# Delta-rule solve of a hybrid network: inverse and scan in 32x32 tiles, each level of the inverse in two halves

### Which function is being tuned?

```
T = jnp.where(tri, 0.0, -(kb @ k.T))           # per chunk and head, strictly lower
for i in range(1, chunk):
    T[i, :] += T[i, :] @ T                     # with the line below: inverse of (I - T)
T = T + I
u, w = T @ v, T @ kb
def step(S, (qi, ki, ui, wi)):                 # 16 chunks, one after the other
    attn = jnp.where(fmask, 0.0, qi @ ki.T)
    u2 = ui - wi @ S
    oi = qi @ S + attn @ u2
    return S + ki.T @ u2, oi
fs, fl = fir(v, fir_short), fir(v, fir_long)   # 3 and 31 taps, beside the solve
```

### What was edited?

Spread operands, their zeroing at the start and the copies into them go. Every product of the inverse and the scan is made of multiplications with 32x32 weights in the four diagonal (or, for the products with the values and keys, all) tiles of the array. A level runs in two halves of tokens with a PSUM bank each; VectorE copies the first `y`, ScalarE the second; X is turned by VectorE instead of TensorE. Own scores move behind level 2, and gather in one bank instead of four. The multiplications with zeros in the solve go, from the levels and the scan. VectorE takes seven filter taps instead of eight. The outputs are copied once, by VectorE, instead of by four copies. The diff, without the tables of signal counts:

```diff
-TURN, PAIR, UPDATE, STATE_TERM, HEADS = 0, 1, 7, 6, 2
-TURNED_GRAM = (0, 1, 6, 7)
+GRAM, TURNED_GRAM, VALUES_BANKS, KEYS_BANKS = (2, 3, 4, 5), (0, 1, 6, 7), (0, 1, 2, 3), (4, 5, 6, 7)
+UPDATES, PAIRS, SCORES, SPARE, KEYS_TOKENS, VALUES_TOKENS = (0, 4), (1, 3), 2, 5, 6, 7
...
-OWN_TAPS = 8
+OWN_TAPS = 7
...
-        XT = A.take(NT, CHUNKS, CHUNK)
-        spread_X = A.take(NT, DH, CHUNKS, CHUNK)
-        spread_Y = A.take(NT, CHUNKS, DH, CHUNK // 2)
-        turned_X = spread_Y.rearrange("p t c h k -> p (t c h k)")[:, 0:L]
-        spread_w = A.take(NC, DH, CHUNK)
-        spread_k = A.take(NC, DH, DK)
+        Y = A.take(NT, DH, CHUNK // 2)
+        XT = A.take(NT, DH, CHUNK)
+        w_T = A.take(L)
+        keys_turned = A.take(NC, DK)
...
-            return ap.rearrange("p (a b k) -> p a b k", a=NC, k=1 << n)
+            return ap.rearrange("p (a b k) -> p a b k", b=CHUNK >> n + 1, k=1 << n)
...
-                            m = mm(banks[r, HEADS + n, tok], k_T[r, tok], q_T[r, tok])
+                            m = mm(banks[r, SCORES, tok], k_T[r, tok], q_T[r, tok])
                     m.then_inc(sig["at_ready"], 1)
 
-                def turn_X():
-                    for t in range(NT):
-                        m = pe.transpose(banks[:, TURN, t * P:(t + 1) * P], X[:, t, :, :].rearrange("p h k -> p (h k)"), ident[:, :])
-                    m.then_inc(sig["xt_ready"], 1)
-
-                grams(range(HEADS, HEADS + DH), kb_T, k_T)
+                def level(n):
+
+                    half = CHUNK // 2
+                    for x in range(2):
+                        pe.wait_ge(*due("xa_ready", 1 if n == 1 else 2 * n - 2 + x))
+                        if x == 0:
+                            pe.wait_ge(*due("joined", n))
+                        for a in range(NC // 2):
+                            for c in range(CHUNKS):
+                                r, at = rows_of(c), x * NC // 2 + a
+                                m = mm(banks[r, PAIRS[x], a * half:(a + 1) * half], gram_joins[r, n - 1, at * CHUNK:(at + 1) * CHUNK],
+                                       upper(tiles_X[r, at:at + 1, :], n))
+                        m.then_inc(sig["y_ready"], 1)
+                    for x in range(2):
+                        if x == 0:
+                            pe.wait_ge(*due("yb_dve", n))
+                        else:
+                            pe.wait_ge(*due("yb_act", n))
+                        pe.wait_ge(*due("xt_done", 2 * n - 1 + x))
+                        for a in range(NC // 2):
+                            for c in range(CHUNKS):
+                                r, at = rows_of(c), x * NC // 2 + a
+                                m = mm(banks[r, UPDATES[x], a * half:(a + 1) * half], tiles_XT[r, at, :], tiles_Y[r, at, :])
+                        m.then_inc(sig["z_ready"], 1)
+
+                grams(GRAM, kb_T, k_T)
                 pe.wait_ge(*due("qk_done", 3))
                 grams(TURNED_GRAM, k_T, kb_T)
                 pe.wait_ge(*due("xa_ready", 1))
                 pe.wait_ge(*due("gram_done", 2))
-                turn_X()
+                level(1)
                 pe.wait_ge(*due("qk_done", 4))
-                for src, bank in ((kb_T, STATE_TERM), (vb_T, UPDATE)):
+                for src, bank in ((kb_T, KEYS_TOKENS), (vb_T, VALUES_TOKENS)):
                     for t in range(NT):
                         m = pe.transpose(banks[:, bank, t * P:(t + 1) * P], src[:, t * P:(t + 1) * P], ident[:, :])
                     m.then_inc(sig["tok_ready"], 1)
+                level(2)
                 own_scores()
-                for n in range(1, LEVELS + 1):
-                    half = CHUNK // 2
-                    pe.wait_ge(*due("xb_ready", 4 * n))
-                    pe.wait_ge(*due("joined", n))
-                    for t in range(NT):
-                        for x in range(DH):
-                            m = mm(banks[rows_of(x), PAIR, t * CHUNKS * half:(t + 1) * CHUNKS * half],
-                                   gram_joins[:, n - 1, (t * DH + x) * CHUNK:(t * DH + x + 1) * CHUNK],
-                                   upper(spread_X[:, t, x, :, :], n))
-                    m.then_inc(sig["y_ready"], 1)
-                    if n > 1:
-                        fill(1, banks[:, STATE_TERM, :])
-                    pe.wait_ge(*due("yb_ready", 4 * n))
-                    pe.wait_ge(*due("xt_done", n))
-                    if n == 1:
-                        pe.wait_ge(*due("tok_done", 2))
-                    for t in range(NT):
+                level(3)
+                level(4)
+                pe.wait_ge(*due("xt_done", 2 * (LEVELS + 1)))
+                pe.wait_ge(*due("tok_done", 2))
+                pe.wait_ge(*due("at_done", 1))
+                for t in range(NT):
+                    for n in range(DH):
                         for c in range(CHUNKS):
-                            m = mm(banks[rows_of(c), UPDATE, t * DH * half:(t + 1) * DH * half], XT[:, t, c, :],
-                                   spread_Y[:, t, c, :, :].rearrange("p h k -> p (h k)"))
-                    m.then_inc(sig["z_ready"], 1)
-                    fill(2, banks[:, STATE_TERM, :])
-                    if n < LEVELS:
-                        pe.wait_ge(*due("xa_ready", n + 1))
-                        turn_X()
-                pe.wait_ge(*due("xb_ready", 4 * (LEVELS + 1)))
-                for src, bank in ((vb_tok, UPDATE), (kb_tok, PAIR)):
-                    for t in range(NT):
-                        for x in range(DH):
-                            m = mm(banks[rows_of(x), bank, t * P:(t + 1) * P], src[:, t, rows_of(x)],
-                                   spread_X[:, t, x, :, :].rearrange("p c k -> p (c k)"))
-                    m.then_inc(sig["wu_ready"], 1)
+                            r = rows_of(c)
+                            m = mm(banks[rows_of(n), VALUES_BANKS[c], t * CHUNK:(t + 1) * CHUNK], XT[r, t, n, :], vb_tok[r, t, rows_of(n)])
+                m.then_inc(sig["wu_ready"], 1)
+                for t in range(NT):
+                    for n in range(DH):
+                        for c in range(CHUNKS):
+                            r = rows_of(c)
+                            m = mm(banks[rows_of(n), KEYS_BANKS[c], t * CHUNK:(t + 1) * CHUNK], kb_tok[r, t, rows_of(n)], XT[r, t, n, :])
+                m.then_inc(sig["wu_ready"], 1)
 
                 def outputs(c):
 
@@ -1363,34 +1369,35 @@
                     if c:
                         for n in range(DH):
                             r = rows_of(n)
-                            mm(banks[r, HEADS + n, tok], states[r, c, :], q_T[r, tok], start=False, stop=False)
+                            mm(banks[r, OUTPUTS, tok], states[r, c, :], q_T[r, tok], start=False, stop=False)
                     for n in range(DH):
                         r = rows_of(n)
-                        m = mm(banks[r, HEADS + n, tok], u2[r, c, :], within[r, c, :], start=(c == 0), stop=(c == NC - 1))
+                        m = mm(banks[r, OUTPUTS, tok], u2[r, c, :], within[r, c, :], start=(c == 0), stop=(c == NC - 1))
                     return m
 
-                pe.wait_ge(*due("kb_done", 4))
+                pe.wait_ge(*due("keys_turned", 1))
                 for c in range(NC):
                     if c == 0:
                         pe.wait_ge(*due("ub_ready", 1))
                     else:
                         if c == 1:
-                            pe.wait_ge(*due("wb_ready", 4))
+                            pe.wait_ge(*due("wb_ready", 1))
                         pe.wait_ge(*due("S_ready", c))
                         at = (c % 2) * DK
-                        mm(banks[:, STATE_TERM, at:at + DK], spread_w[:, c, :, :].rearrange("p h k -> p (h k)"), states[:, c, :])\
-                            .then_inc(sig["ws_ready"], 1)
-                        stay_warm(banks[:, PAIR, :], STEP_WARM)
+                        for n in range(DH):
+                            r = rows_of(n)
+                            m = mm(banks[r, STATE_TERM, at:at + DK], w_T[r, c * CHUNK:(c + 1) * CHUNK], states[r, c, :])
+                        m.then_inc(sig["ws_ready"], 1)
                         pe.wait_ge(*due("u2_ready", c))
                     if c < NC - 1:
-                        mm(banks[:, TURN, 0:DK], spread_k[:, c, :, :].rearrange("p h k -> p (h k)"), u2[:, c, :], start=(c == 0),
-                           stop=False).then_inc(sig["su_ready"], 1)
+                        for n in range(DH):
+                            r = rows_of(n)
+                            m = mm(banks[r, STATE, 0:DK], keys_turned[r, c, :], u2[r, c, :], start=(c == 0), stop=False)
+                        m.then_inc(sig["su_ready"], 1)
                     if c >= BEHIND:
                         if c == BEHIND:
                             pe.wait_ge(*due("at_masked", 1))
                         outputs(c - BEHIND)
-                    elif 1 <= c < NC - 1:
```

(170 more changed lines are left out.)

### Where does the old version spend its time?

How to read it: one execution, slowest core, us unless ns; L and a number is a source line. 1 busy time by engine, 2 the same in 40 slices (tenths; PEclk the granted TensorE clock), 3 DMA queues, 4 the chain that set the end, 5 groups by cost and what they waited for, 6 DMA issues and landing times.

```text
span 866.9 us, 10625 instructions; the slowest of 8 cores (857.9 to 866.9 us)
## 1 busy us (share of the span) xinstructions
PE 764.2 (88%) x4171; PEld 390.7 (45%) x4171; DVE 431.7 (50%) x857; ACT 329.9 (38%) x500; POOL 103.0 (12%) x127
## 2 busy tenths in 40 slices
PE   5668897999989899979997979998999897789998
PEld 2546453444443456535443335754444355533443
DVE  3682333688245376349762635534433358634332
ACT  3556311446630345424664216435022355431121
POOL 2157430100000100000000001002000223100000
PEclk9585666999979799999999989989999989789999
DMA  2008900000000000000000020000000000000000
GB/s 59 3 3 231 294 1 1 0 1 1 1 0 1 0 1 2 1 1 1 1 1 0 1 82 16 1 2 0 0 1 0 1 0 2 1 1 0 0 1 12
DMA packets 9974, 15.65 MB, mean 18 GB/s; under 512 B 3970, under 2 KB 6788, under 8 KB 9412
## 3 DMA queue, kind: packets, MB, share of 16 engines
q1 hardware_dynamic: 9924, 14.97, 6.0%
HBM read 14.70 MB, written 0.26 MB: 17 GB/s over the span
## 4 chain that ended last, share of the span: by engine, by line
PE 70%; DVE 15%; ACT 6%; issue 6%; POOL 1%; POOLq 0%; DMA 0%; ACTq 0%; DVEq 0%; SPq 0%; PEldq 0%
PE banks L661 65%; DVE work L1622 5%; ACT L2081 3%; ACT work L2081 2%; ACT delta L2081 1%; PE banks L696 1%; PE banks L805 1%; POOL kept L2485 1%; DVE hT L1500 1%; ACT sq L2081 1%; PE banks L765 1%; PE banks L811 1%; PE banks L681 0%; POOLq L623 0%; DMA ident<-in_ident 0%
## 5 line engine op out<-in xcount | busy, mean ns | idle before, releaser
L2081 ACT ACTIVATE work<-banks 128x512 f32<-128x512 f32 (+8 forms) x261 | 172.7, 681 | 278.9 <-PE banks L661 272.0
L661 PE MATMUL banks<-work,weights 128*128 128x512 f32 (+1 forms) x432 | 211.3, 617 | 7.5 <-DVE work L1832 2.3
L661 PEld LDWEIGHTS banks<-work,weights 128*128 128x128 f32 (+1 forms) x432 | 81.0, 197 | 105.3 <-issue 88.4
L1622 DVE TENSOR_REDUCE work<-banks 128x1 f32<-128x512 f32 (+3 forms) x192 | 113.2, 620 | 28.7 <-PE banks L661 27.5
L661 PE MATMUL banks<-km,qs 128*128 128x512 f32 (+5 forms) x224 | 94.4, 447 | 7.9 <-DVE work L1622 2.7
L1890 DVE TENSOR_TENSOR work<-work,banks 128x512 f32<-128x512 f32 x64 | 44.0, 687 | 100.6 <-ACT work L2081 76.9
L661 PE MATMUL banks<-hT,weights 128*128 128x512 f32 x156 | 79.3, 615 | 3.4 <-ACT work L2081 2.4
L661 PE MATMUL banks<-delta 32*32 32x32 f32 (+7 forms) x1072 | 60.8, 272 | 20.1 <-ACT delta L2081 8.0
L661 PE MATMUL banks<-qa,km 128*128 128x512 f32 (+5 forms) x256 | 71.1, 370 | 0.6 <-DVE qa L1708 0.2
L661 PE MATMUL banks<-zeros_b 128*128 128x512 bf16 (+2 forms) x273 | 71.5, 355 | 0.0
L661 PEld LDWEIGHTS banks<-km,qs 128*128 128x128 f32 x224 | 41.3, 189 | 52.0 <-DVE work L1622 34.6
(11 more groups left out here) (278 smaller groups left out, 794.9 us busy)
## 6 DMA issues: line engine op xcount, KB each, us to landing
weights<-in_mo_gate SPq DMA_DIRECT2D x1, 2048.0 KB
weights<-in_mo_up SPq DMA_DIRECT2D x1, 2048.0 KB
weights<-in_mo_down SPq DMA_DIRECT2D x1, 2048.0 KB, 7.7
weights<-in_ff_w SPq DMA_DIRECT2D x1, 1024.0 KB
delta<-in_band_qk SPq DMA_DIRECT2D x1, 320.0 KB
delta<-in_band_kq SPq DMA_DIRECT2D x1, 320.0 KB
xT<-in_x SPq DMA_DIRECT2D x1, 256.0 KB, 2.7
weights<-in_win_weight SPq DMA_DIRECT2D x1, 256.0 KB
```

The costliest lines, as they stand in the source:

```text
L661: return pe.matmul(o, lhsT, rhs, start=start, stop=stop, skip_group_check=True)
L1622: dve.tensor_reduce(mx[:, g % 2, n:n + 1], s1[:, i % 2, 0:e - a], AX.X, ALU.max)\
L2081: return act.activation(o, i, fn, **k)
```

### What were the times without the change?

| | |
|---|---|
| time, median of 3 runs (lowest to highest) | 868.85 us (868.35 to 871.65) |
| profiled execution: its time, its span | 868.72 us, 866.9 us |
| spans of the 8 cores | 857.9 to 866.9 us |
| busy share PE, DVE, ACT, POOL | 88%, 50%, 38%, 12% |
| granted clock of TensorE, mean of the slowest core | 0.907 |
| granted clock 33 to 39, 39 to 45, 45 to 61, 61 to 66, 66 to 96 us | 0.50, 0.65, 0.98, 0.50, 0.50 |
| VectorE busy 45 to 61, 66 to 96 us | 14.73, 7.03 us |
| GpSimd busy 66 to 96 us | 20.04 us |

### What was predicted before the run?

The prediction took the chain of waits in the delta stage's solve, not the busy share, as the bound. Scan -6, output copy -0.7 and inverse +1.2 gave -5.5 us, so 863.5 us, range 858.5 to 869.5.

### Faster or slower?

Run time went up by 0.77%.

| | before | after |
|---|---|---|
| time, median of 7 runs each | 869.31 us | 877.18 us |
| ratio, 95% interval | | 1.0077 (1.0048 to 1.0106) |
| profiled execution: its time, its span | 868.72, 866.9 us | 873.15, 871.4 us |
| instructions, slowest core | 10,625 | 12,772 |
| mean granted clock, slowest core | 0.907 | 0.898 |

The change made the kernel slower by 0.77%. One of the seven runs of each kernel fell in a slower state of the chip (890.48 and 898.51 us), and the ratio leaves it out. The inverse, not the scan, lost the time: 39.05 to 80.10 us where it was 39.14 to 66.31, 13.9 us more. From the first copy of the state to the last subtraction the scan gained 6.8 us. The other cores show the same: the median of the eight went from 26.8 to 40.1 us for the inverse (first join to first copy of the state) and from 26.3 to 19.8 us for the scan.

The account below looks back on a forecast made before the run.

Parts of the forecast that it names:

- the price of a small multiplication in the inverse: Inverse: 1,408 records at 15 to 18 ns, 21 to 25 us; scan begins near 67.5 us, about 1 us later.
- The strongest way to a slower time: Levels of the inverse: 25 ns a record, inverse 10 us longer, scan gives back 6, 872 us; chance of slower 0.14.
- The scan: Scan: a half step takes 0.66 to 0.77 us instead of 0.92; over 30, 4.5 to 8 us less, middle 6.
- The single output copy: End of the scan: one output copy in place of two saves 0.7 us.
- dropping the multiplications with zeros: Solve: losing this warming costs little, as the clock was at 0.50 through the scan already; no size in us given.
- tail of 14 additions: GpSimd beside the scan: 19.59 us, ending near 88.5, just ahead of the scan's end near 89.5, capping further gain.

### Why was the prediction wrong?

The forecast was 863.5 us, 5.5 faster, within 858.5 to 869.5; the kernel takes 877.18 against 869.31 and is slower.

**The step that failed is the price of a small multiplication in the inverse.** The forecast took 15 ns a record (a float32 multiplication of a 32x32 tile shows as two records, one for each pass) from one dense run of 147 records (2.20 us), set 15 to 18 ns for 1,408 records, and put the start of the scan at 67.5 us, 1 us later than before. It started at 80.10 us. (Its own 25 to 29 us behind 39.8 have their middle at 66.8; that slip is small beside the miss.) Within a burst the 15 ns held: 1.90 us for 128. But a dense burst ended after 128 records, with close to 2 us of idle behind it, so that the mean was 3.85 us / 128 = 30 ns. These waits, which no semaphore explains, came to 16.1 us between 39 and 82 us; without them the scan would have started near 64 us, an estimate (80.10 less 16.1). The sample was shorter than two batches and came after other work, during which instructions may have piled up; that was not tried. The kernel before had the sign too, and it was passed over. In its timeline of TensorE 1.82 us of "issue" stand between the 160th and the 161st record of the products of keys with keys:

```profile
33.51 1.86 PE L661 MATMUL banks<-delta 32*32 32x32 f32 x160 [1.60 <-DVE delta L1933]
37.20 1.21 PE L661 MATMUL banks<-delta 32*32 32x32 f32 x96 [1.82 <-issue]
```

**The main cause is the instruction supply of TensorE.** Its instructions came in batches of 256, one each 3.85 us, and the inverse in small tiles has too many of them. From the first join, which starts the inverse, to the copy of w, which ends it, the changed kernel needs 40.9 us. With 256 tiny multiplications with zeros (512 instructions) more it needed 48.4, with 13.8 us of wide multiplications with zeros and only 64 instructions more 42.3, and with each multiplication in one pass in place of two (1,280 instructions fewer, the same tiles, the same clock of 0.50) 21.2. Those are slowest cores; the medians of the eight, to the first copy of the state, are 40.1, 48.0, 43.6 and 22.5 us. The kernel with the old inverse and only the scan changed ran in 861.55 us, 0.90% faster than before, against 0.77% slower for the whole change. So the inverse in small tiles is the loss, and its instruction count is the reason. Why a batch takes 3.85 us stays open; as the wide multiplications took the place of waits, a batch comes while the one before it runs.

The Trainium skill, "Runtime: NRT & Kernel Launch", section "Instruction fetch mechanics", says that an engine's instructions are refilled in blocks of 16 KiB, 256 instructions, that the next page is fetched while the current one executes, and that the cost of crossing a block is mostly hidden. The trace agrees on the block (16 KB packets, bursts of 256) and not on the hiding: a block took 3.85 us, and TensorE ran it in 1.90 when it held small multiplications alone.

**The range and the other side.** The strongest way to a slower time was named as a record of 25 ns, an inverse 10 us longer and 872 us. That is close to what happened (30 ns on average, 13.9 us, 877.18), but by luck more than by mechanism: it was thought of as slow tiles, and the tiles ran at 15 ns between waits. It was given too little weight (0.14 for slower) and left outside the range.

**The scan was right in its mechanism.** A half step (a product on TensorE and VectorE's subtraction or copy behind it) was forecast at 0.66 to 0.77 us in place of 0.92, as two 128-column weight loads of 0.25 us each would go; it measured 0.64, just under the range. Over 29 half steps that is 8.1 us; a wait for issue of 1.34 us at the start of the scan took back 1.3, and 6.8 are left (26.8 to 19.9), with 6 forecast. So the closeness to 6 is in part luck.

**The single output copy was right:** 0.7 us from the first copy to the next part. What was missing is the wait of 2.00 us in the last outputs, so that they ended 3.8 us after the last subtraction's step in place of 1.6, or 2.2 us later.

**Clock.** That dropping the multiplications with zeros costs little held. In the scan the granted clock was 0.50 before and after. In the levels it fell from 0.98 to 0.50, and that cost nothing that shows: with wide multiplications with zeros put into the levels it reached 1.00 in level 2, and the levels ended no earlier.

**GpSimd.** Its tail of 14 additions was forecast to end near 88.5 us and to cap the gain. It starts behind ScalarE's copy of w, so it moved with the inverse and ended at 102.3 us, before the outputs at 104.1. With the scan alone changed GpSimd ended at 87.8 us, near the forecast, and the outputs at 88.4; but for a wait for issue of 3.90 us in them it would have been the limit there.

**The sum.** To the start of the next part: +13.9 (inverse) -6.8 (scan) +2.2 (last outputs) -0.7 (one copy) -0.1 (start) = +8.5 us, which is 104.86 less 96.41. Some 1.6 us came on top up to 149.10 us, where the layer's output is added. One cost in there seems to be a collision, and at 2.4 us it is more than the 1.6, so something else came sooner: the load of the later weights starts behind the inverse and ends later, so GpSimd's set-up behind it runs together with VectorE's short operations. Those took 3.02 us for three in the kernel after, at 130.85, and 0.59 us in the kernel before (start us, us, engine, line, operation):

```profile
130.85 3.02 DVE L2024 TENSOR_SCALAR delta<-delta 128x16 f32<-128x16 f32 x3
```

```profile
122.45 0.59 DVE L2029 TENSOR_SCALAR delta<-delta 128x16 f32<-128x16 f32 x3
```

At that time GpSimd was setting memory to a constant in the kernel after (its timeline), and was done at 116.8 us in the kernel before:

```profile
130.45 1.80 POOL L2543 MEMSET kept<- 128x2048 f32 x1
132.31 0.95 POOL L2544 MEMSET kept<- 128x1024 f32 x1
```

This was read from the traces and not tried apart. Of the 10.0 us at 149.10 the profiled execution has 4.5 left at its end, and the medians differ by 7.9. The later layers are the same code in both kernels; where the difference between 10.0 and 4.5 came back was not settled.

### What carries over to other kernels?

Count TensorE's instructions in a stretch, weight loads and both passes of a float32 multiplication included, and set 3.85 us for each 256 beside the work that they do: here 15 ns an instruction was close to the floor, while one pass of a 32x32 multiplication and its weight load ran in 15 ns for the two. In this kernel small tiles paid where a dependency leaves TensorE idle anyway, as in the scan (64 instructions in 1.29 us a chunk), and lost where they replaced one wide multiplication by four in a row. Take a throughput from a sample of the trace that is longer than a batch, and look for idle time put down to "issue" at equal distances.

### What was not expected of the hardware?

- TensorE ran 256 instructions of small multiplications each 3.85 us, and in the products behind the levels each 3.45: bursts of 1.90 us (1.52 in the products) at a granted clock of 0.50, then mostly 1.7 to 2.1 us of idle time that no semaphore explains. Ten 16 KB packets of the instruction queue came in 40 us of this, at 1.5% of the DMA engines' time.
- The waits depend on the number of instructions far more than on what they do: 13.8 us of wide multiplications fitted into them for 1.3 us on the slowest core and 3.5 by the median of the eight.
- With the DMA engines busy loading weights (a share of 0.94 in 80 to 85 us) one such wait was 3.90 us in the kernel with the scan alone changed. Other cores of that run show 3.4 and 3.6 at the same place, and one core of the changed kernel 3.5 (share 1.02 in 100 to 104 us); without that load none was above 2.5 us in the inverse of the changed kernel.
- Three operations of VectorE on 128x16 took 3.02 us in place of 0.59 beside GpSimd's memory sets; whether those were the reason was not tried.
